# Row loads of the sorting pass begun by ScalarE, through eight row buffers for four

## The edit

ScalarE begins the row loads now, inside `stage_row` and so in its own DMA queue, right after the wait for the buffer and ahead of the two copies; SyncE's program keeps the node loads and stores only. There are eight `edge_rows` and `at_four` buffers with eight sets of semaphores, and the groups are walked in eights (`octets`). In the node stage the four calls of `stage_row` of a chunk are spread between the steps of ScalarE's work on it, where they stood together at its end. The loads of `by_dst` use the first four buffers as before, with semaphores of their own.

```diff
--- before.py
+++ after.py
@@ -110,8 +110,7 @@
     STEP_UNROLL = 8
     assert NSTEPS % STEP_UNROLL == 0 and BLOCKS + 1 <= P and G == 4
     QUADS = NG // 4
-    SORT_AHEAD = CHUNKS + 1
-    assert NG % 4 == 2 and SORT_AHEAD < QUADS
+    assert NG % 8 == 2 and CHUNKS + 1 < QUADS
 
     def dram(name, rows, width):
         return nc.dram_tensor(name, (rows, width), F32).ap()
@@ -183,8 +182,8 @@
         tmax = [sb(f"tmax{k}", [P, 2, G]) for k in range(2)]
         expo = [sb(f"expo{k}", [P, 2, G]) for k in range(2)]
         count = [sb(f"count{k}", [P, G]) for k in range(2)]
-        edge_rows = [sb(f"edge_rows{k}", [P, G, RW]) for k in range(4)]
-        at_four = [sb(f"at_four{k}", [P, G], I32) for k in range(4)]
+        edge_rows = [sb(f"edge_rows{k}", [P, G, RW]) for k in range(8)]
+        at_four = [sb(f"at_four{k}", [P, G], I32) for k in range(8)]
 
 
         ARENA = 15168
@@ -269,8 +268,9 @@
                                                                 sem("totals_in"), sem("starts_out"))
         rank_steps, places_ready, path_in, path_out, path_ready = (sem("rank_steps"), sem("places_ready"), sem("path_in"),
                                                                    sem("path_out"), sem("path_ready"))
-        rows_in, row_keys_at, rows_sent = ([sem(f"{name}_{m}") for m in range(4)]
+        rows_in, row_keys_at, rows_sent = ([sem(f"{name}_{m}") for m in range(8)]
                                            for name in ("rows_in", "row_keys_at", "rows_sent"))
+        by_dst_in = [sem(f"by_dst_in_{m}") for m in range(4)]
         from_at, x_at = sem("from_at"), [sem(f"x_at_{m}") for m in range(4)]
         with_attr, sent_at = sem("with_attr"), sem("sent_at")
         spread_at, step_out, step_added = sem("spread_at"), sem("step_out"), sem("step_added")
@@ -367,18 +367,35 @@
                 body(i, 0)
                 body(i, 1)
 
-        def quads(eng, body, first=0):
-
-            for i in range(first, first + 1):
-                for m in range(4):
-                    body(i, m)
-            with eng.Fori(first + 1, QUADS - 1) as i:
+        def quads(eng, body):
+
+            for m in range(4):
+                body(0, m)
+            with eng.Fori(1, QUADS - 1) as i:
                 for m in range(4):
                     body(i, m)
             for i in (QUADS - 1, QUADS):
                 for m in range(4 if i < QUADS else 2):
                     body(i, m)
 
+        def octets(eng, body, chunks_too=False):
+
+            if not chunks_too:
+                with eng.Fori(0, HALF) as i:
+                    for s in range(2):
+                        for m in range(4):
+                            body(i, s, m)
+                for m in range(4):
+                    body(HALF, 0, m)
+            for m in range(4):
+                body(HALF, 1, m)
+            with eng.Fori(HALF + 1, QUADS // 2) as i:
+                for s in range(2):
+                    for m in range(4):
+                        body(i, s, m)
+            for m in range(2):
+                body(QUADS // 2, 0, m)
+
         def quad_last(i, m, ahead):
 
             return isinstance(i, int) and 4 * i + m + ahead >= NG
@@ -404,11 +421,15 @@
             ends = l + (isinstance(i, int) and i == QUAD_USES[m])
             return 16 * (G * (l * QUAD_USES[m] + i) - (m == LAST_QUAD) * UNUSED * ends)
 
-        def rows_loaded(i, m):
-
-            return 16 * (i + 1) + 16 * quad_last(i, m, 1)
-
-        ROWS_IN = [16 * QUAD_USES[m] + 16 * (m == LAST_QUAD) for m in range(4)]
+        OCTET_USES = [len(range(r, NG, 8)) for r in range(8)]
+
+        def octet_last(i, s, m):
+
+            return isinstance(i, int) and 8 * i + 4 * s + m == NG - 1
+
+        def octet_moved(i, r):
+
+            return 16 * G * i - 16 * UNUSED * (r == (NG - 1) % 8 and isinstance(i, int) and i == OCTET_USES[r])
 
         def after_initial(eng):
 
@@ -428,8 +449,8 @@
 
         def after_places(eng):
 
-            for m in range(4):
-                eng.wait_ge(rows_sent[m], quad_moved(0, QUAD_USES[m], m))
+            for r in range(8):
+                eng.wait_ge(rows_sent[r], octet_moved(OCTET_USES[r], r))
 
         def after_edges(eng, l):
 
@@ -560,20 +581,6 @@
             store_init(HALF, 0, TAIL)
             load_mlp()
 
-            def load_edge_rows(i, m):
-
-                wait(sp, rows_sent[m], quad_moved(0, i, m))
-                if quad_last(i, m, 1):
-                    left = G - 1 - UNUSED
-                    sp.dma_start(edge_rows[m][:, 0:left, 0:D], edge_attr_32[0:MAIN * P, :].rearrange(
-                        "(p t) w -> p t w", p=P)[:, MAIN - left:MAIN, :]).then_inc(rows_in[m], 16)
-                    sp.dma_start(edge_rows[m][0:REST, left, 0:D], edge_attr_32[MAIN * P:E, :]).then_inc(rows_in[m], 16)
-                    return
-                sp.dma_start(edge_rows[m][:, :, 0:D],
-                             edge_attr_32[0:MAIN * P, :].rearrange("(p t) w -> p (t w)", p=P)[
-                                 :, ds((4 * i + m) * (G * D), G * D)].rearrange("p (t w) -> p t w", w=D)
-                             ).then_inc(rows_in[m], 16)
-
             def load_by_dst(i, m):
 
                 if not (isinstance(i, int) and i == 0):
@@ -581,7 +588,7 @@
                 n = len(quad_tiles(i, m))
                 sp.dma_start(edge_rows[m][:, 0:n, :].rearrange("p t w -> p (t w)"),
                              by_dst.rearrange("(p t) w -> p (t w)", p=P)[:, ds((4 * i + m) * (G * RW), n * RW)]
-                             ).then_inc(rows_in[m], 16)
+                             ).then_inc(by_dst_in[m], 16)
 
             def load_nodes(l):
                 def body(i, s, n):
@@ -620,33 +627,22 @@
             def nodes(l):
                 load = load_nodes(l)
 
-                def edges_too(i, s):
-                    if l == 0:
-                        for m in range(4):
-                            load_edge_rows(2 * i + s, m)
-
                 for i in range(2):
                     for s in range(2):
                         load(i, s, CH)
-                if l == 0:
-                    for m in range(4):
-                        load_edge_rows(0, m)
                 with sp.Fori(2, HALF) as i:
                     for s in range(2):
                         load(i, s, CH)
-                        edges_too(i - 2 + s, 1 - s)
                         store_nodes(l, i - 2, s, CH)
                 load(HALF, 0, TAIL)
                 for i in (HALF - 2, HALF - 1):
                     for s in range(2):
-                        edges_too(i + s, 1 - s)
                         store_nodes(l, i, s, CH)
                 store_nodes(l, HALF, 0, TAIL)
 
 
             after_states(sp)
             nodes(0)
-            quads(sp, load_edge_rows, first=CHUNKS + 1)
 
             sp.wait_ge(factors_cleared, 1)
             for v, to in ((node_vec1, cj), (node_vec1_n2, ci)):
@@ -757,16 +753,17 @@
             send_states(NG // 2 - 1, 1)
 
 
-            def send_row(i, m):
-                pool.wait_ge(rows_in[m], rows_loaded(i, m))
-                pool.wait_ge(row_keys_at[m], i + 1)
+            def send_row(i, s, m):
+                r = 4 * s + m
+                pool.wait_ge(rows_in[r], 16 * (i + 1) + 16 * octet_last(i, s, m))
+                pool.wait_ge(row_keys_at[r], i + 1)
                 pool.sem_inc(pool_turns, 1)
-                for t in quad_tiles(i, m):
-                    nc.gpsimd.indirect_dma_start(by_dst, bass.IndirectOffsetOnAxis(at_four[m][:, t:t + 1], 0),
-                                                 edge_rows[m][:, t, :], None, bounds_check=bound[P * TILES - 1],
-                                                 oob_is_err=True).then_inc(rows_sent[m], 16)
-
-            quads(pool, send_row)
+                for t in range(G - UNUSED if octet_last(i, s, m) else G):
+                    nc.gpsimd.indirect_dma_start(by_dst, bass.IndirectOffsetOnAxis(at_four[r][:, t:t + 1], 0),
+                                                 edge_rows[r][:, t, :], None, bounds_check=bound[P * TILES - 1],
+                                                 oob_is_err=True).then_inc(rows_sent[r], 16)
+
+            octets(pool, send_row)
 
 
             def edges(l):
@@ -985,16 +982,20 @@
                                          scale=eps1[:, 0:1]).then_inc(n_next, 1)
 
                 def body(i, s, n):
-                    if l == 0 and behind(i, s):
-                        exponentials(*behind(i, s))
+                    if l == 0:
+                        stage_row(i, s, 0)
+                        if behind(i, s):
+                            exponentials(*behind(i, s))
+                        stage_row(i, s, 1)
                     if before(i, s):
                         deviation(*before(i, s))
+                    if l == 0:
+                        stage_row(i, s, 2)
                     square(i, s, n)
                     if l == 0:
+                        stage_row(i, s, 3)
```

(27 more changed lines are left out.)

## The program it belongs to

```python
edge_index = jnp.stack([src, dst])
x = _layernorm(x + _L0_gnn_ref(x, edge_index, edge_attr_2, ...))      # attention over row = src
x = _layernorm(x + _L1_gnn_ref(x, edge_attr_32, ..., edge_index))     # see below
x = _layernorm(x + _L2_gnn_ref(x, src, dst))                          # mean over dst
x = _layernorm(x + _L3_gnn_ref(x, node_vec1, node_vec1_n2, src, dst)) # weighted sum over dst

def _L1_gnn_ref(x, edge_attr, eps, W1, b1, W2, b2, edge_index):       # only the last of 5 layers matters,
    for l in range(N_LAYERS):                                         # since each starts from the same x
        out = jax.nn.relu(_gine_layer(x, edge_attr, src, dst, eps[l], W1[l], b1[l], W2[l], b2[l], n_nodes))

def _gine_layer(x, edge_attr, src, dst, ...):
    msg = jax.nn.relu(x[src] + edge_attr)                             # edge_attr: 50000 rows of 32
    agg = jax.ops.segment_sum(msg, dst, num_segments=n_nodes)
    h = (1.0 + eps_l) * x + agg
    h = jax.nn.relu(h @ W1_l.T + b1_l)
    return h @ W2_l.T + b2_l
```

## Baseline

| what | value |
|---|---|
| time, median of 3 runs | 4679.39 us (4676.18 to 4680.34) |
| time of the profiled execution | 4683.64 us |
| its span in the profile | 4681.9 us |
| busy: DVE / POOL / PE / ACT | 3737.3 / 3353.7 / 2592.8 / 955.6 us |
| chain that ended last, by engine | POOL 26%, issue 19%, DVE 9%, DMA 6% |
| chain that ended last, POOL's sends L765 | 5% of the span |
| stage of the sorting pass | about 1750 to 2377 us of the span |

### One profiled run, no edit

The page is one execution under the profiler, slowest core; times in us unless marked ns, Lnnn a source line. Parts: engine busy times, 40 slices in busy tenths (PEclk is TensorE's granted clock), DMA queues, the critical chain, the costliest instruction groups (busy, mean ns, idle before and its releaser), DMA issues.

```text
span 4681.9 us, 58152 instructions
## 1 busy us (share of the span) xinstructions
PE 2592.8 (55%) x9278; PEld 1506.0 (32%) x9278; DVE 3737.3 (80%) x10249; ACT 955.6 (20%) x2522; POOL 3353.7 (72%) x2970
## 2 busy tenths in 40 slices
PE   5777777777777750000037777785777600777730
PEld 5544444444444430000013333452333300333310
DVE  7788888888888886654038888897888898888889
ACT  2222222222322222222001111371000011000011
POOL 4477777777777775777778888267777656777767
PEclk9655555555555555555557777896888855888865
DMA  8300000000000013332111111141000022000024
GB/s 265 103 13 13 13 13 13 13 13 13 13 13 13 13 20 132 105 110 75 27 30 24 24 24 24 44 145 42 12 12 12 10 108 113 12 12 12 12 78 145
DMA packets 194908, 221.07 MB, mean 47 GB/s; under 512 B 111661, under 2 KB 169916, under 8 KB 194874
## 3 DMA queue, kind: packets, MB, share of 16 engines
q1 hardware_dynamic: 107290, 173.91, 11.5%
q0 software_dynamic: 87584, 46.82, 6.5%
HBM read 114.29 MB, written 106.23 MB: 47 GB/s over the span
## 4 chain that ended last, share of the span: by engine, by line
POOL 26%; issue 19%; DVE 9%; DMA 6%; PE 1%; ACT 1%; DVEq 1%; POOLq 0%; SPq 0%; ACTq 0%
POOL xg L777 19%; POOL by_dst L765 5%; DMA edge_rows<-by_dst 3%; DVE xs L1661 1%; DMA edge_rows<-in_edge_attr_dram 1%; POOL xg L784 1%; DVE arena L1704 1%; DVE small L1696 1%; DVE xs L1645 1%; DMA x<-arena 1%; DMA by_dst<-edge_rows,at_four 1%; DVE small L1709 1%; DVE arena L1719 0%; PE psum L1229 0%; DVE arena L1633 0%
## 5 line engine op out<-in xcount | busy, mean ns | idle before, releaser
L1229 PE MATMUL psum<-arena 128*128 128x256 f32 (+1 forms) x2928 | 1207.5, 541 | 1360.2 <-DVE arena L1817 1353.2
L777 POOL DMA_INDIRECT xg<-x,at_four x1173 | 1227.4, 1046 | 353.0 <-issue 317.0
L1229 PEld LDWEIGHTS psum<-arena 128*128 128x128 f32 x2928 | 563.6, 241 | 2005.2 <-DVE arena L1817 2000.4
L1815 DVE TENSOR_SCALAR arena<-row_no,keys 128x128 f32<-128x128 f32 x1464 | 425.1, 290 | 421.9 <-ACT arena L1061 216.3
L1817 DVE SCALAR_TENSOR_TENSOR arena<-attr,keys,arena 128x256 f32 (+1 forms) x1464 | 715.3, 489 | 2.6
L1828 DVE TENSOR_TENSOR xs<-xs,psum 128x256 f32 x1470 | 608.1, 414 | 1.9 <-DVE xs L1828 0.8
L765 POOL DMA_INDIRECT by_dst<-edge_rows,at_four x391 | 436.2, 1116 | 190.8 <-issue 115.5
L689 POOL DMA_INDIRECT xg<-in_x_dram,dst_at x391 | 403.6, 1032 | 153.8 <-issue 130.2
L1153 PE MATMUL psum<-w_b,arena 32*128 32x160 f32 x784 | 351.8, 550 | 0.0
L1151 PE MATMUL psum<-w_a,arena 128*128 128x160 f32 x784 | 338.0, 535 | 1.2 <-ACT arena L891 1.2
L689 POOL DMA_INDIRECT st<-state_even,src_at x196 | 201.2, 1026 | 140.3 <-DMA state_odd<-arena 79.1
(11 more groups left out here) (207 smaller groups left out, 4779.5 us busy)
## 6 DMA issues: line engine op xcount, KB each, us to landing
x<-arena SPq DMA_DIRECT2D x48, 768.0 KB, 3.5
xg<-x,at_four POOLq DMA_INDIRECT x1173, 2.5
state_even<-arena SPq DMA_DIRECT2D x16, 840.0 KB, 4.5
state_odd<-arena SPq DMA_DIRECT2D x16, 840.0 KB, 6.1
arena<-state_even SPq DMA_DIRECT2D x16, 840.0 KB, 4.5
arena<-state_odd SPq DMA_DIRECT2D x16, 840.0 KB, 6.7
arena<-x SPq DMA_DIRECT2D x16, 768.0 KB, 5.2
x_plain<-arena SPq DMA_DIRECT2D x16, 768.0 KB, 3.3
```

The lines of the kernel that those rows point to most:

```text
L777: nc.gpsimd.indirect_dma_start(xg[m][:, t, :], None, xt[l], bass.IndirectOffsetOnAxis(at_four[m][:, t:t + 1], 0), bounds_check=bound[NT - ...
L1229: nc.tensor.matmul(bank(b, HB * w), picked[b], spread_flat[b][:, 0:HB * w], start=True, stop=True).then_inc(step_out, 1)
L1815: v.tensor_scalar(picked[b], row_no[:, :], keys[:, ds(t, 1), 1], None, ALU.is_equal)
```

## Expected

GpSimd, sending 391 tiles one after another, was taken to bound the kernel where the change acts; 23 + 36 - 9 = 50 us won gave 4630 us, range 4614 to 4655 us.

## On the chip

The kernel now needs 0.84% less time.

| | before | after |
|---|---|---|
| time, median of 4 runs | 4679.86 us | 4640.19 us (4638.84 to 4641.98) |
| ratio, 95% interval | | 0.9916 (0.9899 to 0.9933) |
| span of the profiled execution | 4681.9 us | 4637.1 us |

The change won 39.7 us, where 50 us were forecast. The sorting pass itself became 50.4 us shorter, about what was forecast, and the stages behind it gave about 10 us back.

A forecast was written before the change was run, and what follows sets the result against it.

The forecast's parts named there:

- The first send, 23 us earlier: Sorting pass's start: ScalarE begins the first load at its first exponentials, so GpSimd starts at about 1767, 23 us earlier.
- The later stalls, 36 us: GpSimd's waits at a chunk's end, all four buffers in use and loads behind node loads: eight buffers hide 36.3 us.
- The price of overlap, 9 us: Sends beside VectorE's node work: 40 us more of that work overlaps, at 0.22 us for each us, costing 9 us.
- the feared case: Sorting pass: 196 sends at 1.57 us instead of 1.12 cost 88 us more against 59 won, about 4708 us; slower: 0.04.
- All on the path, since the edge stages behind start earlier by as much: Behind the sorting pass: the whole 50 us won shortens the kernel's time, as the edge stages start that much earlier.
- ScalarE's slack: Sorting pass: ScalarE waited 287.3 us for sent rows, so 98 DMA starts fit in and VectorE's stalls behind it cost nothing.

## Afterwards

### Why the prediction was right in direction and 10 us off in size

**The main cause.** The kernel became 39.7 us faster (4679.9 to 4640.2 us) because GpSimd, which sends 391 tiles one after another in the sorting pass, no longer sat idle for row loads, which ScalarE begins now in a queue of its own: GpSimd's waits for them fell from 75.3 to 13.0 us. 26 of these 62 us lie before the first send, whose load no longer stands behind SyncE's node loads; 36 us were stalls inside the node stage. Out of that, 8.6 us went into slower sends beside a busier VectorE and 3.3 us into issue time, so that the pass became 50.4 us shorter. The stages behind it then gave back about 10 us. So the pass came out at the 50 us forecast partly by luck: 3 us more at the first send met 3 us of issue time that the sum didn't have, as a send that waits for a load has no issue time of its own.

**The first send, 23 us earlier: right, it was 26.** The forecast took the first load to start with ScalarE's first exponentials and 7.2 us to the send. It did start there (0.02 us after them), and the send followed after 4.3 us. The runs split the gain: with ScalarE's queue but the stagings at the end of a chunk the first wait is 26.4 us, with both it is 13.0 us, and with eight buffers and SyncE's loads it stays at 38.9 us. So about half is the queue and half is the place of the first staging.

**The later stalls, 36 us, "hidden by eight buffers": right in size and in what made them, but the buffers weren't needed.** The kernel with ScalarE's queue, the spread stagings and only four buffers has no later stall either: waits and issue time together are 132.3 us, against 131.8 us with eight. And with eight buffers and SyncE's loads where they were, 1.6 us of later waits are left. The stalls were made by two things at once: a buffer came free late, and the one in-order program that could refill it stood at a node load or store. Eight buffers break that alone, and so does ScalarE's queue with the spread stagings. Which of these two does it with four buffers is open.

**The price of overlap, 9 us: right in size, it was 8.6, but partly by luck.** The forecast took 0.22 us for each us of VectorE's work, over 40 us more of it. Laid over each other, the sends and VectorE's instructions of the two traces share 190 us before and 213 us after, so only 23 us more of the work came beside sends. Each us of it cost more in return, 52 us over 190 us before, or 0.27 us. And 1 to 2 us of the 8.6 are not overlap: a send with nothing beside it took 0.982 us in the trace before and 0.986 us in the one after.

These are sends of the changed kernel beside VectorE's work (start us, us, instruction):

```profile
1795.97 1.75 DVE L1721 TENSOR_REDUCE small<-arena 128x48 f32<-128x1536 f32 x1
1796.79 0.98 POOL L762 DMA_INDIRECT by_dst<-edge_rows,at_four  x1 [0.30 <-issue]
1797.63 1.74 DVE L1708 TENSOR_REDUCE small<-xs 128x48 f32 x1
...
1798.07 0.99 POOL L762 DMA_INDIRECT by_dst<-edge_rows,at_four  x1 [0.30 <-issue]
...
1799.36 0.99 POOL L762 DMA_INDIRECT by_dst<-edge_rows,at_four  x1 [0.30 <-issue]
...
1799.89 1.76 DVE L1716 TENSOR_TENSOR arena<-xs,small 128x1536 f32<-128x1536 f32 x1
1800.65 1.86 POOL L762 DMA_INDIRECT by_dst<-edge_rows,at_four  x1 [0.30 <-issue]
1801.57 1.75 DVE L1645 TENSOR_TENSOR arena<-arena,small 128x1536 f32<-128x1536 f32 x1
...
1802.82 1.36 POOL L762 DMA_INDIRECT by_dst<-edge_rows,at_four  x1 [0.30 <-issue]
```

Beside the two reductions a send takes 0.98 to 0.99 us. The send that had begun 0.53 us ahead of the first operation with two input tensors takes 0.99 us too, but the two that begin in the midst of such an operation take 1.86 and 1.36 us, and both end 0.86 us after that operation's end (1799.89 + 1.76 and 1800.65 + 1.86; 1801.57 + 1.75 and 1802.82 + 1.36). This holds in the whole pass: in the changed kernel's trace 105 of the 391 sends take over 1 us, and each ends 0.68 to 0.87 us (median 0.86) after the end of a `tensor_tensor` (VectorE's operation with two input tensors); no send that begins in the midst of a 128x1536 `tensor_tensor` takes under 1 us; and the ten beside one that began 0.2 us or more after them take 0.98 to 0.99 us. So a send is held until the operation under way ends, and the slowing is tied to the kind of VectorE's operation and not to its being busy. That is why the feared case, half of all sends (196) at the 1.57 us of the first one before, didn't come: 105 sends were slowed, where it had been 88. The Trainium skill says (SBUF — State Buffer, "Who interferes with whom") that `tensor_reduce` never contends with GpSimd on trn2, and the trace agrees: 0.98 to 0.99 us. It also says, as an inference, that `tensor_tensor` with both inputs in SBUF takes from GpSimd only reads, and that writing descriptors isn't held up by it. The indirect DMAs of this trace are held up beside it, to 1.36 and 1.86 us above, but a send also reads its places from `at_four`, and no run here shows which part of it is held.

**"All on the path, since the edge stages behind start earlier by as much": this step failed, by about 10 us.** They start 55 us earlier in the traces, 5 us of it won ahead of the pass, which the diff doesn't explain. But from the last send to the end the changed kernel took 2315.7 and 2312.8 us in two traces, the kernel before 2305.2 us, and the kernel with ScalarE's queue and only four buffers 2304.5 us and 4631.3 us in all. So the four added buffers cost something there. Over the whole time it is less sure: the changed kernel's median was 4640.2 us but one more execution took 4633.9 us, and its part ahead of the pass was 4 to 9 us shorter than with four buffers. The buffers sit in no loop of the stages behind. But each buffer is cleared once, and four more instructions at the start of VectorE's program are enough: in the kernel before, with its four clears cut into eight and nothing else touched, the second of the three edge stages behind the pass took 531.3 us and with mere padding of the buffers' size 525.4 us. In that second stage GpSimd's gathers, which set the stage's pace, took 1.058 us each and not 1.042 us, as more of them were long: 105 to 109 of 391 were over 1.025 us in three traces with four clears and 146 to 150 in five with four more. VectorE's issue gap, the time at the turn of its loop in which it waits for nothing that the profile shows, had a median of 0.90 us in the three and 1.04 us in the five.

Shown so are the cause (the clears) and its effect in the traces, some 6 us in that second stage. That the longer gap makes the gathers long, by moving VectorE's operations against them, is argued and not shown. The third stage doesn't show an effect: its issue gap is the same in all eight traces, and its length, 532.3 us with the padding and 533.8 us with the clears, differs by 1.5 us, where two executions of the changed kernel differ by 1.4 us. What the clears do to the whole time was measured too coarsely to confirm it: 3 us more, with an interval of 1.4 us less to 7 us more, and 3 us more with the padding too. The rest of the 10 us, and why a few instructions matter so far behind them, stay open. The Trainium skill describes (Runtime: NRT & Kernel Launch, "Instruction fetch mechanics") that an engine streams its instructions in blocks and that a taken branch out of the blocks at hand stalls the fetch. A loop that has moved by four instructions against such blocks would fit VectorE's longer issue gap, but no run here shows the blocks.

**ScalarE's slack: right.** It took on 98 loads and still waited 290 us for sent rows. That VectorE's node stage ended 75 us earlier (2132 against 2207 us) won nothing, as the pass ends with GpSimd.

### What to carry to other kernels

When a queue's in-order program serves two streams, look at what a load stands behind, not only at how many buffers it has: a queue of its own for the loads, begun by the engine that fills the same buffers and at spread places of its program, left with four buffers as little idle time as with eight (132.3 and 131.8 us). Look at the wait before the first item of a pass by itself; here it was over half of all waiting, and moving the first staging ahead of one long operation was worth 13 us of it. Before adding buffers that aren't needed, count what they add elsewhere, one-time clearing instructions too, and compare the stages behind the change by their own lengths.

### What the runs showed of the hardware that was not expected

Four short clears more at the start of VectorE's program made an edge stage some 3 ms later 4 to 7 us longer, in five traces of five, one of them with no tensor moved, and none of the three traces with four clears shows it (524.6 to 525.4 against 529.8 to 531.3 us). In the same traces VectorE's issue gap at the turn of that stage's loop has a median of 0.90 us with four clears and of 1.04 us with four more.

And an indirect DMA of GpSimd beside VectorE's 128x1536 reductions kept its 0.98 us, while one that began in the midst of a `tensor_tensor` of that size ended only after it, mostly 0.86 us after its end: 105 sends of 391 were over 1 us, up to 2.57 us.
